# A kernel of eight stages on one core: how TensorE and ScalarE enter stages 4 to 8

**Profiler page.** The page is one execution under the profiler, slowest core; times in us unless marked ns, Lnnn a source line. Parts: engine busy times, 40 slices in busy tenths (PEclk is TensorE's granted clock), DMA queues, the critical chain, the costliest instruction groups (busy, mean ns, idle before and its releaser), DMA issues.

```text
span 1673.8 us, 33692 instructions
## 1 busy us (share of the span) xinstructions
PE 1430.4 (85%) x12538; PEld 1083.1 (65%) x12538; DVE 1011.3 (60%) x2801; ACT 726.8 (43%) x1281; POOL 252.6 (15%) x514
## 2 busy tenths in 40 slices
PE   5999999997069489999999965799996999998987
PEld 3666666664059456666666644466665999997667
DVE  4677777674336347777777649344444666664856
ACT  0444434442246324445444433467664555543322
POOL 0000000000521312222221013000000000001433
PEclk7999999996579769999999979699998999998989
DMA  9100000000022200000000000000000000000001
GB/s 301 31 2 1 1 1 2 2 1 1 34 60 71 96 4 5 8 8 8 8 5 5 2 0 2 1 2 2 2 1 1 1 2 2 1 2 1 1 17 35
DMA packets 32673, 30.39 MB, mean 18 GB/s; under 512 B 4536, under 2 KB 29312, under 8 KB 31872
## 3 DMA queue, kind: packets, MB, share of 16 engines
q1 hardware_dynamic: 30464, 24.05, 4.6%
q0 software_dynamic: 2048, 4.20, 0.8%
HBM read 18.01 MB, written 10.22 MB: 17 GB/s over the span
## 4 chain that ended last, share of the span: by engine, by line
PE 71%; DVE 12%; ACT 5%; issue 4%; POOL 4%; DMA 2%; SPq 0%; POOLq 0%; DVEq 0%; ACTq 0%
PE S L355 12%; PE O L1559 7%; PE O L425 6%; PE S L341 5%; PE A L329 4%; PE S L344 4%; PE A L310 3%; ACT probs L647 3%; PE A L330 3%; PE O L429 3%; PE S L1541 2%; DVE nm L826 2%; PE A L446 2%; PE O L2105 2%; PE S L1542 2%
## 5 line engine op out<-in xcount | busy, mean ns | idle before, releaser
L647 ACT ACTIVATE probs<-S 128x1024 f32<-128x1024 f32 x288 | 289.4, 1025 | 170.3 <-PE S L355 161.7
L823 DVE TENSOR_REDUCE nm<-S 128x4 f32<-128x1024 f32 x128 | 151.7, 1214 | 71.5 <-PE S L355 71.2
L156 POOL TENSOR_TENSOR ve<-mv,eps 128x2 f32<-128x2 f32 x112 | 26.3, 235 | 1075.4 <-DVE mv L148 1075.4
L1627 ACT ACTIVATE probs<-S,eb 128x256 f32<-128x256 f32 x256 | 107.5, 473 | 118.1 <-PE S L1543 118.1
L1559 PE MATMUL O<-ew,probs 128*128 128x128 f32 x1024 | 138.2, 278 | 0.3 <-ACT probs L1627 0.2
L654 ACT COPY OT<-O 128x512 f32<-128x512 f32 x96 | 56.2, 585 | 180.5 <-PE O L429 180.5
L1559 PEld LDWEIGHTS O<-ew,probs 128*128 128x128 f32 x1024 | 125.2, 192 | 5.1 <-ACT probs L1627 3.5
L425 PE MATMUL O<-probs,V 128*32 128x256 f32 x1536 | 123.1, 393 | 4.7 <-ACT probs L647 3.4
L329 PE MATMUL A<-hi,spread 128*128 128x256 f32 x384 | 108.0, 314 | 21.5 <-DVE lo L802 8.8
L167 DVE TENSOR_SCALAR X<-res,mv,rstd 128x128 f32<-128x128 f32 x224 | 85.4, 422 | 66.4 <-POOL rstd L160 65.9
L355 PEld LDWEIGHTS S<-KS,QS 32*128 32x128 f32 x1024 | 74.4, 192 | 57.3 <-issue 57.3
(11 more groups left out here) (341 smaller groups left out, 3065.3 us busy)
## 6 DMA issues: line engine op xcount, KB each, us to landing
ew<-in_w SPq DMA_DIRECT2D x2, 2048.0 KB, 10.2
moe_rows<-zeros SPq DMA_DIRECT2D x1, 2944.0 KB, 13.6
xin<-moe_rows SPq DMA_DIRECT2D x23, 128.0 KB, 2.5
ew<-in_w SPq DMA_DIRECT2D x2, 1024.0 KB
out<-X SPq DMA_DIRECT2D x16, 128.0 KB, 1.8
moe_made<-ctx_sb SPq DMA_DIRECT2D x12, 128.0 KB, 1.8
moe_made<-ctxT SPq DMA_DIRECT2D x11, 128.0 KB, 1.8
probs<-in_spread SPq DMA_DIRECT2D x1, 1024.0 KB, 5.2
```

Of the source, the lines that this page charges most:

```text
L647: act.activation(c.probs[:, n].rearrange("p b g l -> p b (g l)"), c.S[:, n % 2], ACT.Exp if soft else ACT.Tanh, scale=self.scale).then_inc ...
L823: dve.tensor_reduce(c.nm[:, 1, 2 * pr:2 * pr + 2, 2 * u:2 * u + 2], slot.rearrange("p b (g k) -> p b g k", g=2), AX.X, ALU.max, negate=Tru ...
L1627: act.activation(w["h"][:, x % 2, j], c.S[:, x % 2, bank, col:col + L], ACT.Relu, bias=w["b1"][:, x * self.NJ + j:x * self.NJ + j + 1]).th ...
```

**Timings so far.**

- median of 3 runs: 1678.48 us (1676.58 to 1684.9)
- profiled execution, its own time: 1675.6 us
- its span, first to last instruction: 1673.8 us
- mean granted TensorE clock: 0.925 of 2.4 GHz
- busy: PE, DVE, ACT, POOL: 1430.4, 1011.3, 726.8, 252.6 us

**Computes.**

```
x = _layernorm(x + _L0_attn_ref(x, ...))   # softmax attention, rotary
x = _layernorm(x + _L0_ffn_ref(x, ...))    # 8 experts, one is kept
x = _layernorm(x + _L1_attn_ref(x, ...))   # latent attention
x = _layernorm(x + _L1_ffn_ref(x, ...))    # channel mix
x = _layernorm(x + _L2_attn_ref(x, ...))   # sigmoid attention, causal
x = _layernorm(x + _L2_ffn_ref(x, ...))    # 8 experts, two are blended
x = _layernorm(x + _L3_attn_ref(x, ...))   # linear attention
x = _layernorm(x + _L3_ffn_ref(x, ...))    # perceptron, 128 -> 512 -> 128
```

**Modification.**

`enter` gets a flag. With it TensorE and ScalarE no longer wait for the event `x` at the start of a stage n > 2 (they still wait for the stage's weights); VectorE and GpSimd do as before. In their place TensorE waits, ahead of the transposes of sequence s, for the event `x` of that sequence in the stage before. Where a bank of PSUM may still be read by VectorE for the stage before, TensorE waits for that reader by name: `res` of sequence 15 ahead of the first v matmul of the channel mix and ahead of the first q matmul of the linear attention, `res` of sequences 14 and 15 ahead of the first two hidden layers of the perceptron, `ctx` of sequence 15 ahead of the first transposes of the experts. The waits stand also inside the stages, once for each sequence.

```diff
@@ Attention.pe, x_transposes(s, par)
-            if self.before:
-                rows = self.before.e["x"]
-                pe.wait_ge(rows.sem, rows.at(s))
+            if self.rows:
+                pe.wait_ge(self.rows["x"].sem, self.rows["x"].at(s))
@@ ChannelMix.pe, tail(s, par)
+            if s == 0:
+                pe.wait_ge(self.rows["res"].sem, self.rows["res"].at(B - 1))
@@ Mlp.pe, middle(s, par)
+            if s < 2:
+                pe.wait_ge(self.rows["res"].sem, self.rows["res"].at(B - 2 + s))
@@ Experts.pe, front(s, par, 0), before the transposes
+                if s == 0:
+                    pe.wait_ge(self.rows["ctx"].sem, self.rows["ctx"].at(B - 1))
+                pe.wait_ge(self.rows["x"].sem, self.rows["x"].at(s))
@@ build
+        for n in range(2, len(phases)):
+            phases[n][1].rows = phases[n - 1][1].e
...
-        def enter(eng, n, done=B - 1):
+        def enter(eng, n, done=B - 1, by_phase=True):
...
-            elif n > 2:
+            elif n > 2 and by_phase:
                 eng.wait_ge(phases[n - 1][1].e["x"].sem, phases[n - 1][1].e["x"].at(done))
@@ block.tensor
-                phase = enter(pe, n)
+                phase = enter(pe, n, by_phase=False)
@@ block.scalar
-                enter(act, n, B - 2).act(act)
+                enter(act, n, by_phase=False).act(act)
```

More of the change, by code:

```diff
@@ L192, in __init__ @@
         self.e = c.events(**ev)
-        self.rest = self.after = self.before = None
+        self.rest = self.after = self.before = self.rows = None
         self.v_bank = c.O[:, 0] if kind == "latent" else c.A[:, 1]
```

**Outcome.** Faster: a run takes 0.7% less time than it did.

The changed kernel takes 1668.28 us, the median of 4 runs (1665.32 to 1670.55), against 1679.26 (1676.58 to 1684.9) for the kernel before. The ratio is 0.993, with an interval of 0.9909 to 0.9951: 11.8 us less by the ratio, between 8.2 and 15.3 (the two medians are 11.0 apart).

What follows compares the result with a forecast made beforehand. VectorE's idle at stage entries, with TensorE on its path, was taken as the bound. The sum 1.2 + 0.7 + 0 + 5.8 + 4.0 = 11.7 us gave 1663.9 or 1666.8, placed at 1665.5, range 1659 to 1673.

Steps and rivals of the forecast that it cites:

- What an entry costs is VectorE's idle: At stage entries: the cost is VectorE's idle behind its last rows, 4.32 us at linear attention, 5.27 at the perceptron.
- Linear attention, 5.8 with ends 3.8 and 6.2: Linear attention's entry: earlier transposes win 4.2 us, or 3.8 at the low clock; a clock staying up adds 1.6.
- The clock term: Linear attention's first three sums: closer together if TensorE's clock stays up, at least 1.3 us, up to 2.0, taken as 1.6.
- Perceptron, 4.0: Perceptron's entry: TensorE's path begins 3.6 us earlier; 4.0 us gain taken, with ends 1.7 and 5.2.
- the two cases that I weighed: Perceptron's clock: rising during the first hidden layer gives 5.2 us, rising late 1.7; the same relative rise as before, 3.6.
- Channel mix, 1.2 with 0.6 as low end: Channel mix's entry: VectorE starts 1.3 us earlier; low-clock matmuls may give part back, leaving 0.6; clock kept up, 2.4.
- Sigmoid attention, 0.7: Sigmoid attention's entry: the rotation follows the v products directly, 0.7 us gain, with ends -1.0 and 2.4.
- Experts, 0: Experts' entry: no gain, since VectorE's splitting of the weights hides TensorE's gate matmuls, with 0.5 us of cover.
- The added waits, 0: Inside the stages: 62 wait instructions of 51 ns lie beside running matmuls, taken as 0, at most 3.2 us.
- clock rival: Clock falls at the linear attention and rises late in the perceptron: gain 7.5 us, about 1669.7; chance 0.17.
- The waits: Rival inside the stages: all 62 added waits cost 51 ns, atop low gains; gain about 4.3 us, 1673; chance 0.09.
- slower rival: Perceptron: the new start leaves the clock down, about 3.6 us lost per sequence; 6 sequences give about 1686; chance 0.03.

Runs made afterwards that it cites:

- the separation of the entries: Two kernels against the one before: only the linear attention and perceptron entries opened, 0.9946; only the channel mix, sigmoid attention and experts entries opened, 0.9987.
- the busy TensorE in the old entry: Kernel before with all its waits, plus 15 unused matmuls in TensorE's pause ahead of the linear attention's entry: 0.9974 of the kernel before.
- The busy kernel: The changed kernel plus 15 unused matmuls in TensorE's pause ahead of the linear attention's last two products: 0.991 of the kernel before.

**Why the prediction was right.**

The forecast was 1665.5 us in a range of 1659 to 1673 and the sum 11.7 us; measured were 1668.28 and 11.8. The time is 2.8 above the forecast since I had placed it between two starting points, one of which, the profiled execution's 1675.6, was low: that execution happened to be quick in stages that the change doesn't touch. From the median alone the sum would have met it within 1.5 us. That the sum of the parts comes within 0.1 is in part luck: linear attention came out 0.7 above what I took and the sigmoid attention's entry somewhat above, the channel mix below, and the interval is 7 us wide.

- **What an entry costs is VectorE's idle.** Right, and the separation of the entries shows it: 9.1 us in the last two, 2.2 in the first three.
- **Linear attention, 5.8 with ends 3.8 and 6.2.** Measured 6.5, above the upper end. The early start was sized rightly (4.2 at the first sum). The clock term was mis-sized: I took 1.6 with 2.0 as its end for the closer first three sums, and they stand 8.53 - 6.20 = 2.3 us closer. That the clock stays up, and that this is worth something by itself, is shown by the busy TensorE in the old entry. TensorE's pause was 2.0 us and not 1.5, and the clock stayed up all the same. The named wait was met with nothing to spare: VectorE wrote `res` of sequence 15 at 1529.21, ScalarE's copy, for which TensorE waits too, ended at 1529.24, so it cost nothing here.
- **Perceptron, 4.0.** Measured 3.9 (3.8 again, and 5.1 in the one profile in which the low clock was shorter, near my upper end of 5.2). Of the two cases that I weighed, the one with the same relative rise of the clock came (3.6); the low first layer was not shortened. The busy kernel shows that the rest of it, 1.3 us at the write and 1.5 behind it, was indeed the clock.
- **Channel mix, 1.2 with 0.6 as low end.** The start moved by 1.26, and 0.6 was left at the first v product, by the mechanism of the low end. Of those 0.6 the first profile shows nothing at the stage's end: two of VectorE's writes before stood 3.48 us apart in place of 3.74, none in the change. The five profiles with this entry open and nothing filled in it gave 0.0, 0.4, 0.1, 0.6 and 0.9 against that one profile of the kernel before; with the entry closed the stage took 65.2 to 66.2 us. The cause of the short steps stays open.
- **Sigmoid attention, 0.7.** 0.8 at the rotation; at the stage's end 1.1, -0.4, 1.6, 1.3 and 1.3 in five profiles, within the ends. Compared with profiles in which the clock fell at the same place, it is 0.8 to 1.7, rather more than the 0.7 that I took.
- **Experts, 0.** Right: the split of the weights covers the gate's matmuls as before.
- **The added waits, 0.** Right: 254 more instructions of this kind cost 1.7 us at most, and the change has 60 (62 were counted).
- **The rivals.** Of the clock rival one half came: the clock did not fall at the linear attention, but in the perceptron it rose 6 us behind the begin of the first hidden layer, as before. The waits did not show. Nothing was given back behind the entries in the last two stages. No sequence beyond the second ran at half clock in the perceptron. (The slower rival's own sum gives 1687 and not 1686; nothing hangs on it.)
- **Transposes and the clock.** I left open whether transposes hold the clock up. They do, at the linear attention's entry. At the channel mix the clock fell again behind the early transposes (low from 993.0 for 6.8 us), where TensorE stood still for 3.8 us; so the upper end of 2.4 did not come, and whether the transposes count can't be read there.

**What to carry to other kernels.**

Read the entry of a stage from the engine that ends last there, and count what that engine waits for behind its own last instruction: that idle is the most that the earlier start itself can win (in the linear attention 4.2 of 4.3 us were won so, and the clock added 2.3), and at an entry covered by other work no gain was found. Where TensorE is on the path behind a pause, a part of the price can be its clock, and here it was bought back by an earlier start that shortens the pause (linear attention) or by matmuls that do nothing (linear attention, perceptron). Waits that are long met cost nothing measurable on TensorE's queue here, so a wait by sequence and by reader can take the place of one for the whole stage.

**What the runs showed of the hardware.**

In the entry of the linear attention, 3.33 us of fp32 transposes held the granted clock at 2.4 GHz through what was a pause of 3.8 us, as 3.40 us of bf16 matmuls did (the stage took 67.65 and 67.19 us, against 71.47 with the pause empty). One instruction of TensorE's queue that only waits holds up to two waits and took 51 ns; 254 of them left the time at 0.9995 (0.998 to 1.001). An execution's first three stages differed by 9 us between profiles (985.8 to 995.0) with the low clock's stretches at other places, which is more than most of the single effects in this study; lengths of stages, taken from one execution, were steadier: among kernels with the change's entries 64.93 to 64.96 in the linear attention, 64.7 to 66.0 in the perceptron, 221.9 to 223.9 in the sigmoid attention.
